# Six GpSimd pairs in the last head group, and two weight conversions on ScalarE

**Profiler page.** How to read it: one execution, slowest core, us unless ns; L and a number is a source line. 1 busy time by engine, 2 the same in 40 slices (tenths; PEclk the granted TensorE clock), 3 DMA queues, 4 the chain that set the end, 5 groups by cost and what they waited for, 6 DMA issues and landing times.

```text
span 473.6 us, 6634 instructions; the slowest of 8 cores (472.3 to 473.6 us)
## 1 busy us (share of the span) xinstructions
PE 463.8 (98%) x2456; PEld 305.4 (64%) x2456; DVE 318.8 (67%) x541; ACT 216.5 (46%) x386; POOL 172.2 (36%) x150
## 2 busy tenths in 40 slices
PE   8899999999999999999999999999999999999997
PEld 8667887687778555544454445443434798888885
DVE  4745658778758888775787677753977876636453
ACT  1454313223221366664766466567885293413210
POOL 1100000000000089876888668889793100000000
PEclk9899999999999999999999999999999999999999
DMA  7947688976035477656568504546343990000002
GB/s 175 314 165 237 182 273 250 262 262 195 0 112 156 105 156 163 131 120 134 129 133 181 115 2 91 112 91 189 114 100 93 226 326 0 1 0 0 2 0 89
DMA packets 28183, 63.78 MB, mean 135 GB/s; under 512 B 3496, under 2 KB 3560, under 8 KB 26872
## 3 DMA queue, kind: packets, MB, share of 16 engines
q1 hardware_dynamic: 26712, 52.88, 40.0%
q0 software_dynamic: 1440, 10.49, 10.9%
HBM read 40.93 MB, written 11.03 MB: 110 GB/s over the span
## 4 chain that ended last, share of the span: by engine, by line
PE 89%; DVE 3%; ACT 3%; DMA 2%; issue 1%; SPq 0%; ACTq 0%
PE bank L662 20%; PE bank L620 13%; PE bank L773 12%; PE bank L764 12%; PE bank L922 9%; PE bank L936 9%; PE bank L789 4%; DMA x_in<-in_x 2%; PE bank L839 2%; DVE mpart L1195 2%; ACT prob L1065 2%; PE bank L584 2%; PE bank L603 2%; PE bank L723 1%; PE bank L595 1%
## 5 line engine op out<-in xcount | busy, mean ns | idle before, releaser
L1195 DVE TENSOR_REDUCE mpart<-bank 128x1 f32<-128x512 f32 x256 | 160.8, 684 | 59.6 <-PE bank L620 59.1
L377 POOL TENSOR_TENSOR pair<-prob 128x512 f32<-128x512 f32 x112 | 151.2, 1412 | 77.0 <-ACT prob L1065 69.7
L1065 ACT ACTIVATE prob<-bank 128x512 f32<-128x512 f32 x256 | 132.7, 614 | 66.4 <-PE bank L764 64.1
L620 PE MATMUL bank<-ks,qs 96*128 96x512 f32 x256 | 107.2, 427 | 1.6 <-DVE mpart L1195 0.9
L764 PE MATMUL bank<-qs,ks 97*128 97x512 f32 x256 | 92.4, 408 | 1.3 <-ACT prob L1065 1.1
L620 PEld LDWEIGHTS bank<-ks,qs 96*128 96x128 f32 x256 | 47.5, 188 | 49.8 <-DVE mpart L1195 27.2
L764 PEld LDWEIGHTS bank<-qs,ks 97*128 97x128 f32 x256 | 47.5, 189 | 24.8 <-ACT prob L1065 14.9
L773 PE MATMUL bank<-prob,vs 128*32 128x512 f32 x512 | 62.1, 598 | 0.0
L560 POOL TENSOR_TENSOR rstd<-var_eps,minus_half 128x1 f32<-128x1 f32 x20 | 12.3, 615 | 128.0 <-DVE var_eps L1144 128.0
L1041 ACT ACTIVATE st<-bank,qkv_b 128x512 fp32r<-128x512 f32 x20 | 13.6, 688 | 44.7 <-PE bank L662 42.7
L773 PEld LDWEIGHTS bank<-prob,vs 128*32 128x32 f32 x512 | 13.6, 109 | 29.0 <-ACT prob L1065 14.7
(11 more groups left out here) (144 smaller groups left out, 638.8 us busy)
## 6 DMA issues: line engine op xcount, KB each, us to landing
ks<-k_dram SPq DMA_DIRECT2D x45, 256.0 KB, 6.3
pair<-pair POOLq DMA_DIRECT2D x10, 1024.0 KB, 7.6
w_raw<-in_fc_w SPq DMA_DIRECT2D x8, 1024.0 KB, 13.4
k_dram<-st SPq DMA_DIRECT2D x15, 512.0 KB, 5.3
ada<-in_ada_w SPq DMA_DIRECT2D x6, 1024.0 KB, 13.2
x_in<-in_x SPq DMA_DIRECT2D x8, 512.0 KB, 11.8
qs<-q_dram SPq DMA_DIRECT2D x12, 256.0 KB, 7.9
q_dram<-st SPq DMA_DIRECT2D x4, 512.0 KB, 6.8
```

What stands on the lines that cost most here:

```text
L377: engine.tensor_tensor(pair[pair_slot(s, p)][:, j, :], prob[2 * p % RING][:, j, :], prob[(2 * p + 1) % RING][:, j, :], ALU.add).then_inc(p ...
L620: nc.tensor.matmul(mx_ps[n % NBANK][:, :], qs[s % 3][0:STACK, j, q * P:(q + 1) * P], ks[s % 2][0:STACK, j, c * CH:(c + 1) * CH], start=Tru ...
L1065: nc.scalar.activation(prob[kt % RING][:, j, :], score_bank(HG * n + j)[:, :], ACT.Exp, scale=SCALE).then_inc(exp_done, 1)
L1195: nc.vector.tensor_reduce(mpart[:, jq, c:c + 1], mx_ps[n % NBANK][:, :], AX_X, ALU.max).then_inc(mx_free, 1)
```

**Timings so far.**

| | before |
|---|---|
| device time, three runs | 475.39, 478.91, 523.32 us |
| the profiled execution's own time, and the span of its slowest core | 475.67 us, 473.6 us |
| TensorE busy | 463.8 us (98%) |
| VectorE, ScalarE, GpSimd busy | 318.8, 216.5, 172.2 us |
| first load of the last group's stage issued (all scores of group 2 made) | 319.94 us |
| last key sum of the last group | 364.39 us, 1.04 us long |
| ScalarE conversion of a 128x2048 weight, later in the kernel | 1.90 us |
| VectorE conversions of wp and w1, last group | 2.19 and 2.16 us |

**Computes.**

```python
h = modulate(_layernorm(x, ln1_w, ln1_b), msa_shift, msa_scale)
q, k, v = jnp.split(h @ qkv_w + qkv_b, 3, axis=-1)        # then 16 heads of 32
scores = jnp.einsum('bhqd,bhkd->bhqk', q, k) / jnp.sqrt(jnp.float32(HD))
attn = jax.nn.softmax(scores, axis=-1)
a = jnp.einsum('bhqk,bhkd->bhqd', attn, v)
x = x + msa_gate[:, None, :] * (a @ proj_w + proj_b)
h = modulate(_layernorm(x, ln2_w, ln2_b), mlp_shift, mlp_scale)
x = x + mlp_gate[:, None, :] * (gelu(h @ fc1_w + fc1_b) @ fc2_w + fc2_b)
```

**Patch.** GpSimd adds all of pairs 0 to 5 in the last group; pair 0 is joined into pair 1 by DMA; no exps are summed directly; the four buffers are used in turn in every group. The upper parts of wp and of w1's first quarter are made by ScalarE, after the exps of key tiles 5 and 7, and VectorE's lower part of wp moves from its step 4 to step 6.

```diff
-LAST_PAIRS = (0, 2, 4, 5)
-FINAL_PAIRS = {6: 0, 7: 1}
-FIRST_DIRECT = 2
+LAST_PAIRS = (0, 1, 2, 3, 4, 5)
+FINAL_PAIRS = (6, 7)
...
-JOINED = (..., {0: 2})
-SUMS_AT = (..., {2: 14, 4: 12, 5: 16})
+JOINED = (..., {0: 1})
+SUMS_AT = (..., {1: 10, 2: 12, 3: 14, 4: 14, 5: 16})
...
 def pair_slot(s, p):
-    if s == LAST and p in FINAL_PAIRS:
-        return FINAL_PAIRS[p]
-    return p % 4 if s < LAST else LAST_PAIRS.index(p)
+    return p % 4
...
         def add_pair(engine, s, p, j):
             if j == 0:
-                n = pair_slot(s, p) if s == LAST else p
-                a, b = (s, n - 4) if n >= 4 else (s - 1, n + 4)
+                a, b = (s, p - 4) if p >= 4 else (s - 1, p + 4)
                 if a >= 0 and b in JOINED[a]:
                     engine.wait_ge(*joined(a, JOINED[a][b]))
+                elif a == LAST:
+                    engine.wait_ge(slot_summed, 1)
...
-            def direct_sums(kt):
-                if kt == FIRST_DIRECT:
-                    pe.wait_ge(den_copied, LAST)
-                for j in range(HG):
-                    nc.tensor.matmul(den_ps[j * HD:(j + 1) * HD, :], ones[:, :], prob[kt % RING][:, j, :],
-                                    start=(kt == FIRST_DIRECT), stop=False)
...
+            def upper_wp():
+                act.wait_ge(wp_gated, 1)
+                nc.scalar.activation(wp_hi[:, :, :], wp_raw[:, :, :], ACT.Copy).then_inc(wp_hi_done, 1)
...
+                    if s == LAST and kt == 5:
+                        upper_wp()
+                    if s == LAST and kt == 7:
+                        upper1(0)
...
-                return {4: [gate_wp, wp_upper, wp_lower], 5: [gate_bias, add_bias], 6: [w1_upper], 9: [w1_lower, lambda: split_a(0)],
+                return {4: [gate_wp], 5: [gate_bias, add_bias], 6: [wp_lower], 9: [w1_lower, lambda: split_a(0)],
                         14: [lambda: split_a(1)], 15: [lambda: split_a(2)]}
...
             def add_final(p, j):
-                if p == PAIRS - 2 and j == 0:
-                    dve.wait_ge(*joined(LAST, 2))
-                elif j == 0:
-                    dve.wait_ge(slot_summed, 1)
+                if j == 0:
+                    dve.wait_ge(slot_summed, p - 4)
```

More of the change, by code:

```diff
@@ L154, in tile_at @@
     return pos - 2 if c == 0 else pos
-JOINED = ({0: 1, 2: 3, 4: 5}, {0: 1, 2: 3, 4: 5}, {0: 1, 2: 3, 4: 5}, {0: 2})
-SUMS_AT = ({1: 10, 3: 14, 6: 16, 5: 18, 7: 18}, {1: 10, 3: 14, 6: 16, 5: 18, 7: 18}, {1: 10, 3: 14, 6: 16, 5: 18, 7: 18}, {2: 14, 4: 12, 5: 16})
+JOINED = ({0: 1, 2: 3, 4: 5}, {0: 1, 2: 3, 4: 5}, {0: 1, 2: 3, 4: 5}, {0: 1})
+SUMS_AT = ({1: 10, 3: 14, 6: 16, 5: 18, 7: 18}, {1: 10, 3: 14, 6: 16, 5: 18, 7: 18}, {1: 10, 3: 14, 6: 16, 5: 18, 7: 18}, {1: 10, 2: 12, 3: 14, 4: 14, 5: 16})
 DEN_AT, RECIP_AT, NORM_AT = 3, 6, 10
@@ L779, in key_sums @@
                 first, final = list(SUMS_AT[s])[0], list(SUMS_AT[s])[-1]
-                if s < LAST and p == first and s >= 1:
+                if p == first and s >= 1:
                     pe.wait_ge(den_copied, s)
@@ L789, in key_sums @@
                     last = nc.tensor.matmul(den_ps[j * HD:(j + 1) * HD, :], ones[:, :], pair[pair_slot(s, p)][:, j, :],
-                                            start=(s < LAST and p == first), stop=(p == (final if s < LAST else PAIRS - 1)))
+                                            start=(p == first), stop=(p == (final if s < LAST else PAIRS - 1)))
                 if s < LAST or p == PAIRS - 1:
                     last.then_inc(sums_done, 1)
-                elif p == 2:
+                else:
                     last.then_inc(slot_summed, 1)
-            def direct_sums(kt):
-                if kt == FIRST_DIRECT:
-                    pe.wait_ge(den_copied, LAST)
-                for j in range(HG):
-                    nc.tensor.matmul(den_ps[j * HD:(j + 1) * HD, :], ones[:, :], prob[kt % RING][:, j, :],
-                                    start=(kt == FIRST_DIRECT), stop=False)
             def values_last(kt):
                 pe.wait_ge(exp_done, HG * (NKT * LAST + kt + 1))
-                if not paired(LAST, kt // 2) and kt // 2 not in FINAL_PAIRS:
-                    direct_sums(kt)
                 values(LAST, kt)
@@ L1313, in add_bias @@
                     nc.vector.tensor_tensor(xres[:, :, :], xres[:, :, :], bp_bc[:, :].rearrange("p (o d) -> p o d", o=1).to_broadcast([P, TT, D]), ALU.add).then_inc(res_biased, 1)
-                def wp_upper():
-                    dve.wait_ge(wp_gated, 1)
-                    nc.vector.tensor_copy(wp_hi[:, :, :], wp_raw[:, :, :]).then_inc(wp_hi_done, 1)
                 def wp_lower():
@@ L1321, in wp_lower @@
                     nc.vector.tensor_tensor(wp_lo[:, :, :], wp_raw[:, :, :], wp_hi[:, :, :].bitcast(F32), ALU.subtract).then_inc(wp_lo_done, 1)
-                def w1_upper():
-                    dve.wait_ge(w1_loaded[0], 16)
-                    nc.vector.tensor_copy(w1_hi[0][:, :, :], w1_raw[0][:, :, :]).then_inc(w1_hi_done, 1)
                 def w1_lower():
```

**Outcome.** The edit cost 1.3% of the run time.

The changed kernel took 481.65, 481.81 and 482.17 us, the kernel before 475.39, 475.53 and 478.91 us; the ratio is 1.0126, 95% interval 1.0094 to 1.0157, so 1.3% or 6.0 us slower. The medians of all runs (481.99 and 477.22 us) hold some executions in which one die ran at a lower clock; ratio and interval leave these out. The profiled execution took 481.65 us, its slowest core (core 1) 479.9 us.

What follows compares the result with a forecast made beforehand. GpSimd's adds were to bound the last head group, pair 5 ending at 363 to 367 us and the group about 4 us later, with nothing else changed: from 475.7 us to 480.0 us, range 475.0 to 485.5.

Steps and rivals of the forecast that it cites:

- the step on ScalarE's conversions: Last head group: the two conversions leave VectorE and cost ScalarE 1.9 us each, affordable as it will wait for GpSimd.
- GpSimd becomes the pace: Last head group: with 24 adds instead of 16, pair 5 ends at 363 to 367 us, the group about 4 us later.
- Pair 0 was put at 332.5: GpSimd's first pair in the last head group ends at 332.5 us, as before.
- VectorE's cost to pairs 1 to 5: Last head group: 16 us of VectorE work beside GpSimd's adds costs them 4 to 8 us.
- From pair 5 to the group's end: Last head group: after pair 5, the last two key tiles' exps take 2.6 us, values and sums another 2 to 2.5.
- The 1.8 us of sums: Last head group: seven sums replace nine, 1.8 us less TensorE work on a path that it fills.
- The strongest way to the other side: Last head group: VectorE hardly slows GpSimd, pair 5 ends by 359, TensorE stays the bound: 474 us; no separate chance given.

**Why the forecast held, and where its account was wrong.**

The forecast was 480.0 us, range 475.0 to 485.5, 4.3 us above the 475.7 us of the profiled execution; measured were 482.0 us, 6.0 us or 1.3% above the kernel before. The time lies in the range, the direction was right, and so was the mechanism: GpSimd's adds set the end of the last head group. Terms of the sum were off and in part offset each other, and the step on ScalarE's conversions was taken further than it holds.

**The main cause.** With six pairs GpSimd makes 24 adds in the last head group instead of 16, and VectorE's work beside them slows them to 1.65 us each in the last unbroken run, where an undisturbed add takes 1.25 us. The last add ends at 365.9 us instead of 359.1, and the group 6.3 us later than before. On all eight cores the last key sum starts 4.7 us after GpSimd's last add, whatever TensorE's clock did there. It takes both, the adds and the VectorE work. With six pairs and the conversions kept, but VectorE's preparing work cut to 8 columns, the last add ended at 357.9, no exp waited for it, and the kernel took 478.7 us, about 3 us less. The same cut in the kernel before, with four pairs, changed nothing (475.5 us).

**A second limit below the first.** The 3 us that are left with VectorE quiet belong to ScalarE's two conversions (1.92 and 2.00 us between exps) and TensorE's clock. With only the conversions moved and four pairs kept the kernel took 478.5 us, and the last head group has the same two lengths on the cores of both kernels, 46.2 and about 47.8 us from the issue of its first load to the start of its last key sum, against 44.4 us before and 51.1 us in the changed kernel. The two limits run side by side, and the later one counts: they do not add up to the 6 us.

**GpSimd becomes the pace.** The forecast said that pair 5 would end at 363 to 367 us on the trace's clock, and the group at 368 to 372. It ended at 365.9, the group at 371.7. This step held, but terms of it were off. Pair 0 was put at 332.5 and ended at 329.0. VectorE's cost to pairs 1 to 5 was put at 4 to 8 us and was 10.1 (329.56 to 365.94 is 36.4 us, where undisturbed pairs and one DMA issue need 26.3). From pair 5 to the group's end it allowed 4.6 to 5.1 us, and 5.7 were needed. VectorE's work was more than what was counted from 332.5 on: a part of gating the weights (3.34 us in all) and adding the bias (3.25 us) now lay beside pair 1, which took 9.00 us, and the adds of pair 6 lay beside pair 5. The Trainium skill, page "SBUF — State Buffer", section "Who interferes with whom", says that a VectorE instruction with two SBUF inputs and a GpSimd instruction that reads SBUF contend for a pair of ports that one holds for its whole instruction, while the other waits in full. This trace agrees: adds take 1.28 us or, beside long VectorE instructions, up to 3.34. Another run goes further: a VectorE instruction waited through sixteen adds, not one. The same section says that a `tensor_reduce` never contends on this chip. That agrees, as in the group before the last the four adds of a pair took 4.99 us, 1.25 us each, while VectorE did almost nothing but such reductions; their input lay in PSUM, so the trace does not show that it is the operation that matters.

**The conversions.** The forecast said that ScalarE could afford 1.9 us twice, as it would wait for GpSimd anyway. In the changed kernel this held as far as the runs go: ScalarE ran without a gap from 331.75 to 345.76 and held up TensorE's scores (3.92 us instead of 2.18), but then it waited 2.18 us for pair 2, and 7.1 us for adds in all. With six pairs and the conversions back on VectorE the kernel took 486.7 us; its four undisturbed cores needed 480.3 to 481.3 us, against 479.0 to 479.9. Six pairs with the conversions on neither engine were not tried. The step fails where GpSimd is not the later one: with four pairs the moved conversions cost 3.1 us. On two cores the granted clock stayed at 1.00, and the group took 1.8 us longer; on the other six it fell, to 0.57 in one window of the slowest, and took about 1.6 us more.

**The 1.8 us of sums.** The strongest way to the other side was that VectorE would hardly slow GpSimd, pair 5 would end by 359, and TensorE would keep the 1.8 us of two sums saved: 474 us. With VectorE quiet pair 5 ended at 357.9, and the kernel took 478.7 us. This case had put the conversions at nothing, because ScalarE would wait for GpSimd, and here it no longer does. The direct sums that fell away lay in front of the point at which TensorE waits for ScalarE, and became waiting; behind it lie seven sums where there were five. Whether six pairs gain anything with neither the conversions on ScalarE nor VectorE's work beside them was not tried.

**Moving the conversions back is no cure.** On three of eight cores a 2.3 us VectorE instruction then waited for sixteen adds and ended after 22.1 us, and TensorE stood still for 4.6 us behind it; the kernel took 486.7 us, about 5 us more than the changed one.

**The clock.** TensorE's granted clock fell to 0.50 behind a wait of 2.3 us, and sixteen value matmuls took 3.64 us instead of 1.92. That looks like a cause, but with TensorE kept busy through the wait, the clock at 1.00 until 356 on the slowest core and until 360 on three others, the kernel took 482.4 us. The low clock ran in time that would otherwise have been spent waiting for GpSimd. Where GpSimd does not set the pace it does count, as the 1.6 us above show.

**Five pairs.** Taking one of the six pairs back gave 2.0 us (479.9 us), with GpSimd's last add at 360.65. On the slowest core the exps still waited 2.19 us for pair 2, the clock fell behind it, and the group took 49.35 us from its first load to its last key sum. On the one core with neither it took 45.4 us. How the 4 us divide between wait and clock was not tried.

**What to carry to other kernels.**

Work given to an engine because it waits anyway is free only while what it waits for stays the later one: two conversions of 3.9 us together cost nothing that the runs show where GpSimd was late, and 1.8 us, or 3.4 us with the lower clock behind them, where it was not. When adds move to GpSimd, count the VectorE work with SBUF operands that will run beside them and price them at the contended rate, here 1.65 to 2.25 us instead of 1.25. While GpSimd has gaps this costs nothing (four pairs: 475.5 us with VectorE quiet, 475.7 us without); with six pairs it moved GpSimd's end by 8 us, of which 3 reached the time before the next limit took over. Work that is saved pays only if it lies behind the last point at which its engine waits for another. And where cores of one execution differ in where the clock fell, comparing them tells the price of the clock from that of the work.

**What the runs showed of the hardware.**

- A VectorE instruction can wait for a whole unbroken run of GpSimd adds, not just for the one under way: a `tensor_tensor` of 2048 columns took 22.10 us beside sixteen adds (19.84 us), one of 8 columns took 7.77 us. The long one was shut out on three of eight cores in one execution, and on a fourth a product of 512 columns took 20.60 us; on core 5 the first instruction took 3.24 us, and the two engines took turns.
- In such a run GpSimd went at full speed, 1.24 us an add; where they took turns it took 1.45 (23.22 us for sixteen) or 1.65 us (26.40 us).
- TensorE's granted clock fell to 0.50 behind a wait of 2.28 us, and stayed at 1.00 over the same 8 us where the wait was filled with matmuls.
- The same program can lose the clock on one core and keep it on another in one execution: with the conversions alone it fell on six cores (0.57 in the window 344 to 348 on core 6) and stayed at 1.00 on cores 0 and 2, behind the same eight scores of 3.92 and 3.93 us.
